# Row places reduced straight to integers, and one copy of the expert hidden layer written as a two-source maximum

### What is the reference?

```python
def _L0_ffn_ref(x, keys, w1, b1, w2, b2, rw, rb):
    E, TOP_K = (16, 4)
    diff = x[:, :, None, :] - keys
    dist2 = jnp.sum(diff * diff, axis=-1)
    logits = -dist2 + jnp.einsum('bld,ed->ble', x, rw) + rb
    topv, topi = jax.lax.top_k(logits, TOP_K)
    w = jax.nn.softmax(topv, axis=-1)
    hidden = jax.nn.gelu(jnp.einsum('bld,efd->blef', x, w1) + b1, approximate=False)
    exp_out = jnp.einsum('blef,edf->bled', hidden, w2) + b2
    sel = jnp.take_along_axis(exp_out, topi[..., None], axis=2)
    return jnp.sum(w[..., None] * sel, axis=2)
```

### What was edited?

The places are summed by a reduction whose output is unsigned integers; the float32 tile between and the cast from it are gone, and so is one semaphore step. In the expert stage the copy that rounds chunks 2 and 3 of the hidden layer to float16 becomes a `tensor_tensor` maximum of the chunks with themselves, with the same values and the same semaphores.

```diff
-        pos_f = sb("pos_f", [P, GT * TOPK])
...
-                wait(dve, "place", 2 * c + 1)
-                v.tensor_reduce(pos_f[:, :], onehot[:, :, :], AX_X, ALU.add).then_inc(sem("place"), 1)
-                wait(dve, "place", 2 * c + 2)
-                v.tensor_copy(pos[p][:, :], pos_f[:, :]).then_inc(sem("pos"), 1)
+                wait(dve, "place", c + 1)
+                with nc.allow_low_precision(reason="whole numbers below 2 ** 17, one of them not zero"):
+                    v.tensor_reduce(pos[p][:, :], onehot[:, :, :], AX_X, ALU.add).then_inc(sem("pos"), 1)
...
-                v.tensor_copy(h[:, 2:4, 0, :], wide[:, 2:4, :]).then_inc(sem("hid_high2"), 1)
+                v.tensor_tensor(h[:, 2:4, 0, :], wide[:, 2:4, :], wide[:, 2:4, :], ALU.max
+                                ).then_inc(sem("hid_high2"), 1)
```

### What does the profiler show before the change?

The page is one execution under the profiler, slowest core; times in us unless marked ns, Lnnn a source line. Parts: engine busy times, 40 slices in busy tenths (PEclk is TensorE's granted clock), DMA queues, the critical chain, the costliest instruction groups (busy, mean ns, idle before and its releaser), DMA issues. The chain is left out here.

```text
span 585.1 us, 15229 instructions
## 1 busy us (share of the span) xinstructions
PE 489.0 (84%) x4476; PEld 422.7 (72%) x4476; DVE 434.5 (74%) x1148; ACT 366.9 (63%) x857; POOL 384.8 (66%) x406
## 2 busy tenths in 40 slices
PE   2678998988899898989644889999998999996591
PEld 2657787877778687877533679899898998995230
DVE  1667789999898999998664797777677676765174
ACT  0434767677667767585534667787787787884044
POOL 6012423787888888787767777777777777777053
PEclk9999998999989998999755899999999999999597
DMA  8030203151332324141317566775566577573793
GB/s 283 19 84 1 66 29 109 33 166 38 106 91 87 113 90 119 38 128 43 122 47 145 138 111 106 165 167 138 113 159 154 97 153 171 81 193 132 291 334 93
DMA packets 97895, 69.55 MB, mean 119 GB/s; under 512 B 71770, under 2 KB 82658, under 8 KB 96673
## 3 DMA queue, kind: packets, MB, share of 16 engines
q1 hardware_dynamic: 83538, 47.02, 30.8%
q0 software_dynamic: 8768, 17.07, 10.9%
q10 hardware_dynamic: 5520, 4.59, 2.4%
HBM read 28.49 MB, written 23.35 MB: 89 GB/s over the span
## 5 line engine op out<-in xcount | busy, mean ns | idle before, releaser
L703 POOL DMA_INDIRECT parts_dram<-arena x144 | 155.4, 1079 | 46.0 <-issue 36.9
L685 POOL DMA_INDIRECT rows_dram<-rows,pos x128 | 134.1, 1047 | 44.8 <-issue 33.6
L904 ACT ACTIVATE arena<-bank,b_s 128x256 f32<-128x256 f32 (+1 forms) x320 | 124.3, 446 | 42.4 <-PE bank L1467 32.2
L1732 PE MATMUL bank<-w_all,arena 128*128 x512 | 97.8, 221 | 5.2 <-DVE arena L1381 3.7
L1733 PE MATMUL bank<-w_all,arena 128*128 x512 | 97.6, 221 | 0.0
L1734 PE MATMUL bank<-w_all,arena 128*128 x512 | 97.5, 221 | 0.0
L1398 DVE TENSOR_TENSOR arena<-bank,arena 128x256 f32<-128x256 f32 x72 | 30.6, 425 | 56.0 <-PE bank L1734 47.0
L1732 PEld LDWEIGHTS bank<-w_all,arena 128*128 128x128 f16 x512 | 50.4, 98 | 7.2 <-issue 6.2
L1733 PEld LDWEIGHTS bank<-w_all,arena 128*128 128x128 f16 x512 | 50.4, 98 | 1.6 <-issue 0.3
L646 POOL TENSOR_SCALAR_AFFINE_SELECT adt_hi<-dta_g 128x1024 fp32r<-128x1024 f32 x16 | 19.7, 1228 | 47.8 <-DVE dta_g L1031 32.8
L1734 PEld LDWEIGHTS bank<-w_all,arena 128*128 128x128 f16 x512 | 50.5, 99 | 0.0
(11 more groups left out here) (282 smaller groups left out, 1474.8 us busy)
## 6 DMA issues: line engine op xcount, KB each, us to landing
rows<-w_all SPq DMA_DIRECT2D x16, 512.0 KB
arena<-parts_dram SPq DMA_DIRECT2D x8, 1024.0 KB, 6.3
w_stage<-in_w1T_dram SPq DMA_DIRECT2D x16, 256.0 KB, 4.0
w_stage<-in_w2T_dram SPq DMA_DIRECT2D x16, 256.0 KB, 2.7
parts_dram<-arena POOLq DMA_INDIRECT x144
arena<-in_xT_dram SPq DMA_DIRECT2D x4, 512.0 KB, 6.9
xT_g<-in_xT_dram SPq DMA_DIRECT2D x8, 256.0 KB, 3.4
arena<-in_x_dram SPq DMA_DIRECT2D x8, 256.0 KB, 3.0
```

Of the source, the lines that this page charges most:

```text
L685: pool.indirect_dma_start(rows_dram, bass.IndirectOffsetOnAxis(ap=pos[p][:, n:n + 1], axis=0), rows[p][:, t, k, :], None).then_inc(sem(f"r ...
L703: pool.indirect_dma_start(parts_dram, bass.IndirectOffsetOnAxis(ap=dst, axis=0), y_s[j % Y_RING][:, h, :], None, bounds_check=limit, oob_i ...
L904: ins = act.activation(hid[p][:, f, n * width:(n + 1) * width], banks[2 * p + f // 2][:, at:at + width], ACT.Gelu, bias=b1_s[:, bass.ds(e, ...
L1732: mm(ps, hd[:, f, 1, rows_of_h], w2[:, f, 0, :], start=(f == 0), stop=False)
```

### How long did it take before?

| what | before |
|---|---|
| median of 3 runs | 589.92 us (586.47 to 590.8) |
| the profiled execution, its own time | 586.79 us |
| its span | 585.1 us |
| TensorE (matmul) busy | 489.0 us (84%) |
| VectorE busy | 434.5 us (74%) |
| ScalarE busy | 366.9 us (63%) |
| GpSimd busy | 384.8 us (66%) |

### What was predicted before the run?

The prediction took VectorE as nearest to the limit in the group stage and TensorE as bounding the expert stage. It summed 589.9 - 7.5 + 0.5 = 582.9 us and predicted 583 us, range 577 to 590.

### What happened to the run time?

New time over old: 0.9951, so close to no change.

| | before | after |
|---|---|---|
| median of 20 runs each | 587.56 us | 585.19 us |
| ratio, 95% interval | 1 | 0.9951 (0.9932 to 0.9970) |
| span of the profiled execution | 585.1 us | 585.9 us |
| VectorE busy | 434.5 us | 443.8 us |
| GpSimd busy | 384.8 us | 386.5 us |

The change is faster by 0.3 to 0.7%, 2.4 us by the medians and 2.9 us by the ratio. The profiled execution of after took 588.41 us, the longest of its 20, so its span alone says nothing on the gain; what single instructions do and wait for can be read from it all the same.

A forecast was written before the change was run, and what follows sets the result against it.

The forecast's parts named there:

- The limit of the group stage: Group stage: VectorE nearest to the limit, 34.24 of 36 us busy, before TensorE with 32.83 and GpSimd with 28.93.
- 60 to 80 per cent of 11.1 us: Group stage: the eight removed casts sum to 11.1 us on VectorE; this share counted as gain, about 7.5 us.
- The likeliest outcome that it named: Whole kernel: faster by over 1%, chance 0.55; within 1% had 0.38, slower by over 1% 0.07.
- The cast's 2.12 us: Group stage: median cast mostly waits inside the instruction for GpSimd's affine selects, 0.174 us at best; integer-output reduction shouldn't wait.
- its wait for the places: Group stage: GpSimd's row sends wait for the casts, 9.7 us in all; removing the casts releases GpSimd too.
- The longer operation of the expert stage: Expert stage: 0.22 us more in each of 72 steps, hidden in 0.65 us waits; about 0.5 us lost in all.
- TensorE bounds this stage: Expert stage: `scaled` waits for TensorE's `down`, 47.0 us over the steps, so VectorE's added 0.22 us fits.
- The way to the other side: Expert stage: all 15.8 us come through against a gain of 7.5, giving 598 us; slower by over 1% had 0.07.

### Why was the prediction nearly right in its time and wrong in its gain?

- **The limit of the group stage was misread, and that is the main cause of the small gain, as far as the runs show one.** The prediction took VectorE, with 34.24 of 36 us busy, to be nearest to the limit and put GpSimd, with 28.93, behind TensorE. But each indirect DMA on GpSimd has 0.30 us of issue in front of it that isn't counted as busy, 5.1 us in the same 36 us, so GpSimd was as near with 34.0. From its first row send to its last send of parts, 436.7 us, GpSimd has 341.6 us busy, 78.6 us issue and only 16.9 us of waiting for VectorE in the trace of before. With 9.5 us of further work on GpSimd the changed kernel took 8 to 9 us longer, with 9.7 us of further work on VectorE only 1 to 4 us. So time on VectorE counts for well under its length, less than the 60 to 80 per cent that the prediction took. That this holds for time taken away as it does for time added is inferred.
- **The size of the gain was therefore too large.** The prediction counted 60 to 80 per cent of 11.1 us, 7.5 us. The change as a whole brought 2.9 us by its ratio (0.9951, interval 0.9932 to 0.9970), the reduction alone 3.8 us (2.4 to 5.2). That the time of 585.19 us fell in the range of 577 to 590 was in part luck: the range reached up to the time before, so no gain at all would have fitted, and the kernel before, timed again, had a median of 587.56 us and not 589.92. The likeliest outcome that it named, faster by over 1%, didn't come about; 0.5% did.
- **The cast's 2.12 us was a wait inside the instruction: right.** In five turns it started as GpSimd's two affine selects did and ended with them; in the others it took about 0.18 us. The reduction with integer output took 419 to 422 ns in every turn of every trace, without a wait, as forecast.
- **What the prediction left out: the wait could pass to other operations.** With the cast gone, the update of the counts (two sources, 16 elements) was drawn out to 2.0 us in two turns of the trace, and in another a product of 256 elements took 1.3 us. In two traces of the whole change and one of the reduction alone, such operations took up 4.1 to 4.9 us again (1.8 in a fourth, with more work in the expert stage), so of the 11.1 us VectorE mostly got back only 6 to 7. This by itself could account for much of the shortfall: 60 to 80 per cent of 6.2 us are 3.7 to 5.0, and the reduction alone brought 3.8. No run tells this share from that of the misread limit. The prediction also counted GpSimd as released from its wait for the places. It waited up to 1.8 us for them in one turn, where it had waited 0.95 before; over all turns the wait fell from 9.7 us only to between 6.4 and 9.0 in four traces with the same group stage as the changed kernel.
- **The longer operation of the expert stage is mostly hidden: right, and a little too kindly judged.** The maximum took 686 ns for the copy's 467, and the scaling's wait for TensorE fell from 47.0 to 33.5 us in exchange. The prediction put 0.5 us on it. A further 29.5 us of VectorE work at the same place cost 1.2 us; the maximum alone was 2.6 us slower than the kernel before (0.4 to 4.8); the whole change stood 0.9 to 1.6 us behind the reduction alone. Some 1 to 3 us are likely; 4 us are within the interval of the maximum alone, but the further work in the expert stage speaks against them. The prediction's reason, that TensorE bounds this stage, wasn't tested against GpSimd: between 341 and 541 us of the trace of before TensorE was busy 188.4 of 200 us, and GpSimd 154.3 with about 43 us of issue beside it.
- **The way to the other side** (all 15.8 us of the maximum come through, 598 us) did not come about.

What stays open: where the 2 to 4 us of gain come from. Single executions of one kernel spread over 5 to 10 us, and the gain doesn't follow GpSimd's waits: with the reduction alone, which gained most, GpSimd waited 17.5 us for VectorE, against 16.9 before. The mean granted clock of TensorE moves with the times (0.933 before, 0.937 with the reduction alone, 0.930 with the maximum alone), and no run tells whether as cause or as effect. Why the maximum alone measured slower, with the same time in the expert stage of its trace and more in the group stage, wasn't found out. With the work added on GpSimd and on VectorE the traces had the group stage about equally long, and why the GpSimd work showed in the expert stage stays open too. A kernel whose affine selects fall at another place of GpSimd's order wasn't tried.

### What carries over to other kernels?

For an engine that issues many small DMAs, add the issue time to the busy time before you say which engine is nearest to the limit: here 28.9 of 36 us busy was, with 5.1 us of issue, an engine with little slack. A cheap way to find the engine whose work costs time is to add the same microsecond of useless work to each candidate in turn and to see where it comes through; it wants enough runs, as two of ten here moved the answer from 1.5 us to over 3. And an operation that is held by another engine's work is not worth its whole duration when it's removed, as the next operation that can be held may take its place.

### What did the runs show of the hardware that was not expected?

A `tensor_tensor` with both sources in SBUF was drawn out beside GpSimd's affine selects just as the cast was: 16 elements took 174 ns at best before the change, 2.0 us in two turns of the changed kernel, where it ended within 0.1 us of the second select, and 2.8 us at most in the kernel with the reduction alone; the reductions of the places, with one source, took 419 to 422 ns in every turn of every trace. The Trainium skill, page "SBUF — State Buffer", section "Who interferes with whom", says that a VectorE instruction with two SBUF inputs contends with a GpSimd instruction that reads SBUF, that casts can as well where their operands allow a mode with two ports, and that `tensor_reduce` on trn2 never does. These traces agree, with the numbers just named and the cast's 0.174 and 2.12 us. By that rule replacing the cast by a reduction takes away one operation that can be held, and leaves the two-source operations ahead of it that can.
